# A projection load cut in two, no products of zeros ahead of it, and three gathers' high products issued before the low parts exist

### Which function is being tuned?

```python
h = rms_norm(rms_norm(emb_table[ids], norm_weight) @ proj_weight.T)      # 512 wide
h = h + attention(layernorm(h), w_qkv, b_qkv, w_out, b_out)              # softmax over the tokens
x = layernorm(h)
comb = top-2 of (softmax(x @ gate_w.T + gate_b) + expert_bias)           # 8 experts
for e in range(8):
    g, u = split(x @ w_gate_up[e].T)                                     # 704 each
    out += (silu(g) * u) @ w_down[e].T * comb[:, e]
return h + out                                                           # 2048 x 512
```

### What does the change do?

The load of the projection's first column half is issued as two loads of two contraction chunks each, with a semaphore apiece; TensorE waits for the first ahead of chunk 0 and for the second ahead of chunk 2. The four products of zeros ahead of the projection are left out. In the gathers of the right columns, the high products of the first three (four blocks) are issued once the high part is ready, and their low products follow when the low part is ready. In a bank with two blocks, start is now set on the first product alone and stop on the last alone, with all high products ahead of all low ones; this holds for every gather.

```diff
--- before.py
+++ after.py
@@ -189,7 +189,7 @@
 
 
         ids_in, cols_in, rows_in, embT_in = (sem(n) for n in ("ids_in", "cols_in", "rows_in", "embT_in"))
-        proj_in = [sem(f"proj_in{n}") for n in range(2)]
+        proj_in = [sem(f"proj_in{n}") for n in range(3)]
         wv_in, wq_in, wk_in, wo_in = (sem(n) for n in ("wv_in", "wq_in", "wk_in", "wo_in"))
         raw_in = [sem(f"raw_in{i}") for i in range(RAW)]
 
@@ -259,7 +259,9 @@
             sp.dma_start(ids_sb[:], ids).then_inc(ids_in, 16)
             sp.dma_start(embT_sb, embT).then_inc(embT_in, 16)
             for n in range(2):
-                sp.dma_start(proj_half[n], projT[n]).then_inc(proj_in[n], 16)
+                two = slice(2 * n, 2 * n + 2)
+                sp.dma_start(proj_half[0][:, two], projT[0][:, two]).then_inc(proj_in[n], 16)
+            sp.dma_start(proj_half[1], projT[1]).then_inc(proj_in[2], 16)
             for part, (dst, landed) in enumerate(((wv, wv_in), (wq, wq_in), (wk[:], wk_in))):
                 sp.dma_start(dst, wqkvT[part]).then_inc(landed, 16)
             sp.dma_start(rows_sb[:], rows.to_broadcast([P, rows.shape[1]])).then_inc(rows_in, 16)
@@ -712,13 +714,11 @@
                 if j % 4 == 3:
                     ins.then_inc(ids_spread, 1)
 
-            keep_busy(1, ps_acc)
-            keep_busy(3, ps_acc, HW)
-
             pe.wait_ge(embT_scaled, 1)
             for n in range(2):
-                pe.wait_ge(proj_in[n], 16)
                 for c in range(DC):
+                    if n == 0 or c == 0:
+                        pe.wait_ge(proj_in[2 if n else c // 2], 16)
                     ins = pe.matmul(ps_h[n], embT_w[:, c], proj_half[n][:, c], start=(c == 0),
                                     stop=(c == DC - 1))
                 ins.then_inc(projected, 1)
@@ -878,18 +878,25 @@
                 if k == DC - 1:
                     ins.then_inc(unit_done, 1)
 
-            def gather(i):
+            def gather_part(i, part):
                 n, first, blocks = GATHERS[i]
-                pe.wait_ge(row_lo_ready, n + 1)
-                if i >= GATHER_BANKS:
-
-                    pe.wait_ge(even_out if i % 2 == 0 else odd_out, (i - GATHER_BANKS) // 2 + 1)
                 for k in range(blocks):
                     token = (first + k) * P
-                    for part in (row_hi, row_lo):
-                        ins = pe.matmul(gather_bank[i % GATHER_BANKS][:, k * OUT_COLS[n]:(k + 1) * OUT_COLS[n]], onehot[:, token:token + P],
-                                        part[:, out_cols[n]], start=(part is row_hi), stop=(part is row_lo))
-                ins.then_inc(gathered, 1)
+                    ins = pe.matmul(gather_bank[i % GATHER_BANKS][:, k * OUT_COLS[n]:(k + 1) * OUT_COLS[n]],
+                                    onehot[:, token:token + P], part[:, out_cols[n]],
+                                    start=(part is row_hi and k == 0), stop=(part is row_lo and k == blocks - 1))
+                return ins
+
+            def bank_free(i):
+                if i >= GATHER_BANKS:
+
+                    pe.wait_ge(even_out if i % 2 == 0 else odd_out, (i - GATHER_BANKS) // 2 + 1)
+
+            def gather(i):
+                pe.wait_ge(row_lo_ready, GATHERS[i][0] + 1)
+                bank_free(i)
+                gather_part(i, row_hi)
+                gather_part(i, row_lo).then_inc(gathered, 1)
 
             first_gate_up_sum()
             for u in range(1, GATES):
@@ -905,7 +912,16 @@
                         turn_inter(GATES - 1)
                     for i in LEFT_AT.get((u - GATES - PAIRS, k), ()):
                         gather(i)
-            for i in range(LEFT, len(GATHERS)):
+
+            EARLY = range(LEFT, LEFT + 3)
+            pe.wait_ge(row_hi_ready, 2)
+            for i in EARLY:
+                bank_free(i)
+                gather_part(i, row_hi)
+            pe.wait_ge(row_lo_ready, 2)
+            for i in EARLY:
+                gather_part(i, row_lo).then_inc(gathered, 1)
+            for i in range(EARLY.stop, len(GATHERS)):
                 gather(i)
```

More of the change, by code:

```diff
@@ L879, in down_piece @@
                     ins.then_inc(unit_done, 1)
-            def gather(i):
+            def gather_part(i, part):
                 n, first, blocks = GATHERS[i]
-                pe.wait_ge(row_lo_ready, n + 1)
+                for k in range(blocks):
+                    token = (first + k) * P
+                    ins = pe.matmul(gather_bank[i % GATHER_BANKS][:, k * OUT_COLS[n]:(k + 1) * OUT_COLS[n]],
[3 more added lines that the diff above has]
+            def bank_free(i):
                 if i >= GATHER_BANKS:
                     pe.wait_ge(even_out if i % 2 == 0 else odd_out, (i - GATHER_BANKS) // 2 + 1)
-                for k in range(blocks):
-                    token = (first + k) * P
-                    for part in (row_hi, row_lo):
-                        ins = pe.matmul(gather_bank[i % GATHER_BANKS][:, k * OUT_COLS[n]:(k + 1) * OUT_COLS[n]], onehot[:, token:token + P],
-                                        part[:, out_cols[n]], start=(part is row_hi), stop=(part is row_lo))
-                ins.then_inc(gathered, 1)
+            def gather(i):
[3 more added lines that the diff above has]
+                gather_part(i, row_lo).then_inc(gathered, 1)
             first_gate_up_sum()
```

### What does the profiler show before the change?

The page is one execution under the profiler, slowest core; times in us unless marked ns, Lnnn a source line. Parts: engine busy times, 40 slices in busy tenths (PEclk is TensorE's granted clock), DMA queues, the critical chain, the costliest instruction groups (busy, mean ns, idle before and its releaser), DMA issues.

```text
span 144.9 us, 2530 instructions
## 1 busy us (share of the span) xinstructions
PE 136.6 (94%) x913; PEld 127.6 (88%) x913; DVE 121.6 (84%) x187; ACT 102.3 (71%) x177; POOL 3.4 (2%) x14
## 2 busy tenths in 40 slices
PE   7999999999997999999999999999999999999760
PEld 2977786779997999999999999999999999999650
DVE  2969995889979999999999999999999999722260
ACT  3249728669999987789998889886976788222340
POOL 2000400020000000000000000000000000000000
PEclk9999999999999999999999999999999999999999
DMA  3998999995398888899998999999989940277187
GB/s 98 415 430 342 402 418 429 434 413 218 98 375 330 361 289 326 325 326 354 398 351 348 343 303 396 393 347 381 360 289 344 362 189 0 81 235 255 49 289 254
DMA packets 9067, 44.76 MB, mean 309 GB/s; under 512 B 848, under 2 KB 4960, under 8 KB 5472
## 3 DMA queue, kind: packets, MB, share of 16 engines
q1 hardware_dynamic: 8912, 44.58, 81.0%
q10 hardware_dynamic: 144, 0.02, 0.1%
HBM read 40.41 MB, written 4.19 MB: 308 GB/s over the span
## 4 chain that ended last, share of the span: by engine, by line
PE 80%; ACT 10%; issue 3%; DVE 2%; DVEq 0%; ACTq 0%
PE ps_gu L844 35%; PE ps_acc L876 11%; PE ps_x L876 10%; ACT slot_hi L335 4%; PE ps_gu L890 3%; PE ps_t L855 3%; PE ps_gu L747 3%; PE ps_acc L701 2%; PE ps_t L890 2%; ACT interT_hi L357 2%; PE ps_acc L765 1%; PE ps_acc L722 1%; PE ps_x L722 1%; DVE slot_lo L465 1%; PE ps_gu L710 1%
## 5 line engine op out<-in xcount | busy, mean ns | idle before, releaser
L335 ACT ACTIVATE slot_hi<-raw 128x704 fp32r<-128x704 f32 x64 | 46.8, 786 | 2.4 <-DMA raw<-gate_up 2.3
L465 DVE TENSOR_TENSOR slot_lo<-raw,slot_hi 128x1408 fp32r<-128x1408 f32 x26 | 41.0, 1617 | 0.0
L844 PE MATMUL ps_gu<-slot_hi,x1T_hi 128*128 128x352 f32 x120 | 39.8, 331 | 0.9 <-DVE slot_lo L465 0.8
L844 PE MATMUL ps_gu<-slot_lo,x1T_hi 128*128 128x352 f32 x120 | 38.9, 324 | 0.0
L844 PE MATMUL ps_gu<-slot_hi,x1T_lo 128*128 128x352 f32 x120 | 38.8, 323 | 0.0
L456 DVE TENSOR_TENSOR slot_lo<-raw,slot_hi 128x816 fp32r<-128x816 f32 (+3 forms) x32 | 26.0, 884 | 0.0
L337 ACT ACTIVATE slot_hi<-raw 128x816 fp32r<-128x816 f32 (+3 forms) x32 | 23.0, 783 | 3.9 <-PE ps_acc L876 2.4
L844 PEld LDWEIGHTS ps_gu<-slot_hi,x1T_hi 128*128 128x128 f32 x120 | 22.6, 188 | 1.4 <-issue 1.3
L844 PEld LDWEIGHTS ps_gu<-slot_lo,x1T_hi 128*128 128x128 f32 x120 | 22.6, 188 | 0.0
L844 PEld LDWEIGHTS ps_gu<-slot_hi,x1T_lo 128*128 128x128 f32 x120 | 22.6, 188 | 0.0
L876 PE MATMUL ps_acc<-slot_hi,interT_hi 128*128 128x272 f32 x44 | 12.8, 292 | 0.0
(11 more groups left out here) (177 smaller groups left out, 219.8 us busy)
## 6 DMA issues: line engine op xcount, KB each, us to landing
raw<-gate_up SPq DMA_DIRECT2D x16, 1408.0 KB, 8.5
raw<-down_left SPq DMA_DIRECT2D x4, 1496.0 KB, 8.9
raw<-down_right SPq DMA_DIRECT2D x4, 1320.0 KB, 8.2
raw<-wqkvT SPq DMA_DIRECT2D x3, 1024.0 KB, 8.7
out<-raw SPq DMA_DIRECT2D x4, 544.0 KB, 3.5
raw<-projT SPq DMA_DIRECT2D x2, 512.0 KB, 4.3
wo<-woT SPq DMA_DIRECT2D x1, 1024.0 KB, 13.6
out<-raw SPq DMA_DIRECT2D x2, 480.0 KB, 3.1
```

The costliest lines, as they stand in the source:

```text
L335: act.activation(gate_part(slot_hi, u)[:, k, :, 0:HALF], gate_raw(u, k), ACT.Copy).then_inc(hi_done, 1)
L465: dve.tensor_tensor(slot_lo[:, u % SPLIT, 0:GATE_COLS].rearrange("p (c n) -> p c n", n=HALF + EXPERTS)[:, 2 * k:2 * k + 4, 0:HALF], raw[:, ...
L844: ins = pe.matmul(ps_gu[:, 2 * (u % 2) + g, 0:HALF], x[:, c], w[:, c, g, 0:HALF], start=(c == 0 and n == 0), stop=(c == DC - 1 and n == 2))
```

### What were the times without the change?

| what | us |
|---|---|
| median of the runs | 146.78 |
| the profiled execution's own time | 146.54 |
| its span | 144.9 |
| TensorE busy | 136.6 (94%) |
| VectorE busy | 121.6 (84%) |
| ScalarE busy | 102.3 (71%) |
| the kernel's DMA, mean over the span | 309 GB/s |

### Faster or slower?

Run time went up by 0.55%.

The changed kernel took 147.73 us, the median of 22 runs (146.96 to 149.2); the kernel before, run beside it 22 times, took 147.03 us (146.44 to 148.08). The ratio is 1.0055, 95% interval 1.0038 to 1.0071: slower by about 0.8 us (0.0055 x 147.03). The two medians differ by 0.70 us; a ratio here weighs all the fast runs (the slow one of 149.2 us is left out of it) and is not the quotient of the medians.

What follows compares the result with a forecast made beforehand. The kernel was taken as bound by TensorE (94% busy), with the change acting at its two ends. Head 0.03 plus tail 0.2 made about 0.23 us, 146.78 to 146.55 us; range 146.2 to 146.9 in 8 of 10.

Steps and rivals of the forecast that it cites:

- What sets the head: Head: ScalarE waits for the value weights until 9.32 us, then works without a break; its order and that load set the head; 0.03 us gained.
- What the split does to the loads: Head: shorter packets and one more issue (0.47 us each) may delay the value weights' load; up to 0.1 us lost.
- The slower way: Head and stores: value weights land some 0.3 us later, all passed down the chain, stores gain nothing; 147.1 us; slower 0.08.
- The 0.55 us that the zeros seemed to hold back: Head: zero products hold TensorE from 5.09 to 5.80; without them the projection can start up to 0.55 us sooner, from 5.25.
- The tail: Right columns' gathers: early high products bring first copy 0.1 to 0.2 us sooner, third about 0.5; 0.2 us counted at the end.
- The clock: Head: rival from the zeros-out experiment, not the forecast: idle TensorE pays by a lower clock, ratio over 1.003; no chance given.

### Why was the prediction wrong?

The forecast was 0.23 us faster, 146.55 us, with 146.2 to 146.9 as its range; the kernel became 0.8 us slower by the ratio of 1.0055, 147.73 us against 147.03 beside it.

The main cause, stated outright: the projection's first half loaded in two pieces makes the loads of the head, that of the value weights among them, arrive later, and the rest of the kernel starts from them. With the split load alone the kernel took 147.68 us against 147.18, ratio 1.0053 (1.003 to 1.0077); the changed kernel with that load whole again took 146.95 us against 147.18, ratio 0.9982 (0.9961 to 1.0004). Nothing else in the change costs anything that can be measured. In the profiled executions ScalarE started on the value weights at 10.13 us (split alone) and 10.93 us (the whole change), against 9.19 to 10.01 us in four with the load whole.

- **What sets the head: right, by a hair.** The prediction said that ScalarE waits for the value weights until 9.32 us and then works without a break, so that this load sets the head. Over the profiled executions of eight kernels (before, after and six variants) that start moved from 9.19 to 11.10 us, and the start of the right columns' high part, 126 us on, moved with it, seven times within 0.2 us. But it was nearly a tie: in the kernel before, the projection's path came 0.03 us behind, and its chain of work that ended last runs through the projection's products; with the load whole again the projection was later by 0.15 us. The split delays both paths: the second half's products started at 7.71 and 8.46 us in the two executions with it, against 7.36 to 7.56 us in four with the load whole.
- **What the split does to the loads: the step that failed.** It was put down as "up to 0.1 us lost if shorter packets and one more issue delay the load", with no row behind the 0.1, and the sum counted it as nothing. That term was mis-sized: it is about 0.8 us by the ratio (0.0053 x 147.18), 0.5 us by the medians. The same bytes did not arrive at the same time: in the profiled executions 344 and 357 GB/s flowed from 4 to 6.5 us with the load split, against 365 to 428 in four with the load whole. The DMA engines' busy share does not show it, as it was 1.04 at 357 GB/s, 1.05 at 421 and 1.00 at 206: it says that a queue has work, not how fast it moves. The slower way was named, with the value weights 0.3 us late, no gain in the stores and 147.1 us, and given a chance of 0.08; the way was right, the size less than half.
- **The 0.55 us that the zeros seemed to hold back: half a step.** The prediction read that the projection could start at 5.25, where the products before the zeros end, but counted only 0.03 us of it, as ScalarE was the later. That so little comes of it was right, the 5.25 was not: without the zeros, and with the load whole, TensorE waited for the projection's load until 5.69 us (5.56 in another kernel), against 5.64 with them. They filled a wait for data. Taking them out alone gave 147.23 us against 147.18, ratio 1.0016 (0.999 to 1.0041).
- **The tail: mechanism right, its 0.2 us not shown.** The forecast was a first copy 0.1 to 0.2 us sooner, a third about 0.5 us sooner, and 0.2 us of it left at the end behind the stores. The first copy came 0.10 us sooner, the third gather's 0.45 us sooner, and the last copy ended 0.45 us sooner, counted from the start of the high part; the last bytes went out only about 0.1 us sooner, at the same 350 GB/s or so, and the span, read to 0.1 us, ended no sooner. With the gathers' new order alone the kernel took 147.16 us against 147.18, ratio 1.0005 (0.9983 to 1.0028).
- **The clock.** TensorE without its zeros, idle for up to 1.1 us before a product, kept the granted clock at 1.00, the 2.4 GHz level, through the head.

What stays open is how the split slows the loads. The first half in one load, but read in runs of 2 KB, gave 1.001 (0.9993 to 1.0027); two loads with runs of 4 KB, split by partitions, gave 1.01 (1.0084 to 1.0117). So shorter runs are not needed for a loss, and by the runs they hardly suffice for this one, though the one profile with them was slow (257 GB/s from 4 to 6.5 us). What is left is one transfer more in the queue, in smaller pieces, and with it every later issue 0.47 us later (the value weights' at 3.04 us in place of 2.57). That is an argument, not a measurement: the partition halves were slow in ways of their own, and no run delayed the issues without a split. The Trainium skill, "DMA: Bandwidth & Descriptors", section "Rules for kernel authors", advises against two transfers to disjoint partition halves, since both use the same engines, and for one 128-partition transfer. The run at 1.01 bears this out: here the two halves cost 1.5 us.

### What carries over to other kernels?

Before a load is cut so that its first user can start sooner, look at who waits for the loads behind it: here the user gained 0.3 us at most, and the loads behind it were late by more. Products of zeros in front of work that waits for data cost nothing that could be measured here; see what the work waits for once they are gone. And where, as here, stores run at their full rate to the end, copies that finish sooner are worth at most what the first store starts sooner.

### What did the runs show of the hardware?

- Two loads of 256 KB over 64 partitions each did not do what one of 512 KB over 128 does: the product that needs them started at 7.49 us, against 5.56 to 5.69 us in four kernels with the load whole, and from 4 to 6.5 us 206 GB/s flowed, against 365 to 428.
- A DMA busy share near 1 went with 206, 257, 357 and 421 GB/s alike over the same 2.5 us.
- The arrival of the same loads varies by itself: with nothing changed in the loads, ScalarE got the value weights at 9.19, 9.32, 9.91 and 10.01 us in four executions, and the kernel before spread over 1.6 us (146.44 to 148.08). In these executions the loads at the very start are where the spread of this kernel begins, as the stretch from there to the right columns' high part took 125.9 to 126.0 us in three of the four and 126.5 us in one.
- A copy phase 0.45 us shorter changed the end by no more than about 0.1 us, since the stores ran at about 350 GB/s from about 1.2 us behind their first bytes on.
